# Filling six waits of TensorE with products of two constant tiles

**Profile.** The page is one execution under the profiler, slowest core; times in us unless marked ns, Lnnn a source line. Parts: engine busy times, 40 slices in busy tenths (PEclk is TensorE's granted clock), DMA queues, the critical chain, the costliest instruction groups (busy, mean ns, idle before and its releaser), DMA issues. The chain is left out here.

```text
span 1183.0 us, 38670 instructions
## 1 busy us (share of the span) xinstructions
PE 1018.6 (86%) x14219; PEld 805.1 (68%) x14222; DVE 744.7 (63%) x2776; ACT 745.8 (63%) x1789; POOL 475.0 (40%) x820
## 2 busy tenths in 40 slices
PE   4899999985876858886799999999999998887954
PEld 1688888844765547776578888888888887422433
DVE  3678888866687378875456565565565554464376
ACT  2688888852676437765267666666666664464467
POOL 1122222207452045555056565565655655112042
PEclk9899999998898779999799999999999999997989
DMA  2443333300000916652365455454454453000001
GB/s 68 125 109 80 80 80 80 80 2 1 1 1 1 346 48 199 200 192 76 96 159 129 127 134 131 119 138 126 124 136 123 130 132 80 28 0 0 1 1 37
DMA packets 71679, 109.87 MB, mean 93 GB/s; under 512 B 12512, under 2 KB 51360, under 8 KB 71424
## 3 DMA queue, kind: packets, MB, share of 16 engines
q1 hardware_dynamic: 69056, 103.06, 31.7%
q0 software_dynamic: 2496, 5.12, 1.6%
HBM read 92.79 MB, written 15.34 MB: 91 GB/s over the span
## 5 line engine op out<-in xcount | busy, mean ns | idle before, releaser
L1533 POOL TENSOR_TENSOR d_p<-d_p,d_rtotal 128x289 f32<-128x289 f32 x256 | 167.5, 665 | 168.3 <-DVE d_rtotal L1691 168.3
L1685 DVE CUSTOM_DVE_ANT_0 d_p<-bank,d_low 128x289 f32<-128x289 f32 x256 | 112.0, 438 | 114.7 <-PE bank L1576 114.7
L1650 ACT ACTIVATE d_p<-d_p,d_nmax 128x289 f32<-128x289 f32 x256 | 137.7, 538 | 57.2 <-DVE d_nmax L1685 51.1
L1699 DVE STREAM_TRANSPOSE d_pT<-d_p 128x320 f32<-128x320 f32 x256 | 128.5, 502 | 55.5 <-POOL d_p L1533 55.4
L1590 PE MATMUL bank<-d_pT,d_xr 32*128 32x128 f32 x5120 | 160.9, 275 | 0.0
L1576 PE MATMUL bank<-x_keyT,d_q 128*128 128x289 f32 x512 | 154.8, 423 | 2.5 <-DVE d_nmax L1685 1.3
L1590 PEld LDWEIGHTS bank<-d_pT,d_xr 32*128 32x128 f32 x5120 | 148.7, 187 | 9.0 <-issue 1.9
L438 ACT ACTIVATE a_p<-a_p,a_nmax 128x257 f32<-128x257 f32 x256 | 116.3, 506 | 30.9 <-DVE a_nmax L475 29.1
L475 DVE CUSTOM_DVE_ANT_0 a_p<-bank,a_low 128x257 f32<-128x257 f32 x256 | 93.8, 422 | 25.4 <-PE bank L388 23.4
L1576 PEld LDWEIGHTS bank<-x_keyT,d_q 128*128 128x128 f32 x512 | 81.9, 189 | 33.3 <-DVE d_nmax L1685 18.0
L1658 ACT ACTIVATE d_latent_part<-bank,x_affine 128x512 f32<-128x512 f32 x64 | 44.0, 687 | 80.0 <-PE bank L1590 80.0
(11 more groups left out here) (335 smaller groups left out, 2133.0 us busy)
## 6 DMA issues: line engine op xcount, KB each, us to landing
d_xr<-key_rows SPq DMA_DIRECT2D x256, 160.0 KB, 3.2
d_low<-mask_low SPq DMA_DIRECT2D x64, 144.5 KB, 3.4
a_ctT<-in_ctxT SPq DMA_DIRECT2D x64, 128.5 KB, 2.1
a_low<-mask_low SPq DMA_DIRECT2D x64, 128.5 KB, 3.0
c_ct<-in_ctx SPq DMA_DIRECT2D x32, 256.0 KB
key_rows<-c_ct SPq DMA_DIRECT2D x32, 256.0 KB
c_w<-in_L_ffn_w SPq DMA_DIRECT2D x8, 578.0 KB, 10.1
c_w<-expert_out SPq DMA_DIRECT2D x8, 256.0 KB, 4.3
```

Source lines behind the costliest of these rows:

```text
L1533: nc.gpsimd.tensor_tensor(p, p, rtotal[:, b % 2, g:g + 1].broadcast_to([128, KEYS]), ALU.mult).then_inc(normed, 1)
L1650: nc.scalar.activation(p, p, ACT.Exp, bias=nmax[:, b % 2, g:g + 1], scale=-1.0, accum_out=total[:, b % 2, g:g + 1]).then_inc(exp_made, 1)
L1685: nc.vector.tensor_tensor_reduce(P[:, b % 2, g, 0:KEYS], S[u % 2], low[:, b % 4, :], -1.0, 3.4e38, ALU.add, ALU.min, accum_out=nmax[:, b % ...
L1699: nc.vector.transpose(pT[:, b % 2, g, :], P[:, b % 2, g, :]).then_inc(turned, 1)
```

**Old kernel.**

| what | value |
|---|---|
| median of 3 runs | 1178.44 us (1175.52 to 1178.54) |
| the profiled execution's own time | 1184.76 us |
| its span in the trace | 1183.0 us |
| mean granted clock of TensorE | 0.951 |
| busy: TensorE, VectorE, ScalarE, GpSimd | 86%, 63%, 63%, 40% |

**Reference program.**

```python
x = x + cross_attention_0(layernorm(x), ctx)     # 16 heads
x = x + memory_attention_0(layernorm(x))
x = x + experts_0(layernorm(x))                  # 8 experts, each row goes to 2 of them
x = x + cross_attention_1(ctx, layernorm(x))     # 16 heads of 64
x = x + recurrent_1(x)
x = x + quantised_ffn_1(x)

def layernorm(x):
    return (x - mean(x)) / sqrt(var(x) + 1e-5)

def experts_0(x):                                # 2048 rows
    logits = x @ router_w + router_b
    gate = softmax over the two largest logits
    h = relu(x @ w1[e] + b1[e])                  # 128 -> 512
    y = h @ w2[e] + b2[e]                        # 512 -> 128
    return sum over the two experts of gate[e] * y
```

**Modification.** A helper `occupied` issues a number of products of `mean_w` with the identity tile into a bank of PSUM whose contents are no longer needed; nothing reads them and they signal nothing. It is called behind the last product of each normalisation (four times, 10 products), behind the products that look up the sorted table (9) and behind the last expert tile (28).

```diff
+def occupied(core, bank, turns):
+
+    for _ in range(turns):
+        core.nc.tensor.matmul(core.bank[:, bank, 0:128], core.mean_w[:], core.ident[:], start=True, stop=True)
...
@@ layernorm, TensorE
                 if s >= 1:
                     pe.wait_ge(squared, before + s)
                     nc.tensor.matmul(var[:, s - 1, :], core.mean_w[:], chunk(sq, s - 1), start=True, stop=True).then_inc(var_ready, 1)
+            occupied(core, 0, 10)
...
@@ experts_0, TensorE
             ins.then_inc(found_made, 1)
             pe.wait_ge(product_kept, 4)
             pe.wait_ge(rows_kept, NCH)
+            occupied(core, 0, 9)
             pe.wait_ge(found_kept, 1)
             pe.wait_ge(weights_made, 1)
             pe.wait_ge(we_loaded, E * 16)
...
             pe.wait_ge(diagonals, 4)
             pe.wait_ge(kept, UNITS + 1)
+            occupied(core, 0, 28)
             for c in range(NCH):
                 pe.wait_ge(parts_loaded[c], CHOICES * 16)
```

**Predicted.** Where the fills stand, TensorE's granted clock was taken to matter. Gains of 4 + 1.5 + 2 + 2.5 = 10 us, less some 0.7 us of late block ends, gave 1169 us, range 1165 to 1175.

**After the run.** New time over old: 0.9935, so faster.

The kernel takes 1170.03 us in the median of 4 runs (1166.29 to 1172.73), against 1178.49 us (1175.52 to 1178.94) before. The ratio of the runs is 0.9935 with a 95% interval of 0.9906 to 0.9965: 4 to 11 us less. It is estimated from the single runs, so it need not be the quotient of the medians (here 0.9928). The forecast was 1169 us, in a range from 1165 to 1175. One of the 19 runs of the kernel before that stand beside the last two experiments took 1484.98 us at a mean granted clock of 0.642, and the ratios leave it out.

The account below looks back on a forecast made before the run.

Parts of the forecast that it names:

- The fills cost almost nothing, since each ends before what TensorE waits for.: All six fills sit in TensorE's waits: direct cost about nothing, at most 0.3 us each at the block's end.
- Nothing is to be had behind the first two, where the clock stayed full.: Behind the first and second normalisations the clock stayed full, so the fills gain nothing there.
- About 4 us behind the third normalisation.: Router's 32 records fall from 6.97 to 3.5 us at full clock; with the next products, about 4 us move.
- 1.5 us for the first expert tiles.: The first two expert tiles, behind the table's fill of nine products, give about 1.5 us.
- 2 us for the mixing, as long as its transfers keep up.: Mixing behind the last tile runs its first 4 us at half clock; it gains 2 us if transfers keep up.
- 2.5 us behind the fourth normalisation.: Behind the fourth normalisation 16 records take 3.65 us and the products after are slow too: about 2.5 us gained.

Follow-up runs that it names:

- the last two experiments: Only the ten products behind the third normalisation, then only those behind the fourth, against the kernel before: 1174.41 us (ratio 0.9971) and 1176.99 us (0.9968).

**Why the prediction came out right in time, and where its terms were off.**

The main cause is TensorE's granted clock behind the fourth normalisation, and with less certainty behind the third. With the ten products behind these two alone the kernel gains 0.46% (0.20 to 0.71%) of the 0.65% (0.35 to 0.94%) that all six fills gain. With the fourth fill alone it gains 0.32% (0.12 to 0.52%), some 3.8 us. When the filling products had 8 columns in place of 128, with the same number of them in the same places, the clock behind the fourth normalisation was at half again and the time was that of before (ratio 1.0017, 0.9984 to 1.0049). Some 2 us of that time are lost behind the last expert tile, where the narrow products ended late.

- *The fills cost almost nothing, since each ends before what TensorE waits for.* Right. Behind a normalisation ten products took 2.4 us, and TensorE's next work began 0.30 us later behind the first three and 0.77 us later behind the fourth. The normalisation without an affine step, from its first product to the next stage, is 0.1 us longer with the fill (11.38 against 11.28 us behind the second). With the fills behind the first two alone the ratio is 1.0011 (0.9988 to 1.0035).
- *Nothing is to be had behind the first two, where the clock stayed full.* The time agrees, by the same run, but the reason was misread. Behind the second normalisation the granted clock was 0.71 in the trace of the kernel before: eight records took 5.06 us, and 3.67 with the fill. Behind the first it was full in that one trace, but four other kernels without a fill there show it at 0.50 to 0.62 (5.37 to 6.58 us for eight records, and 3.67 with the fill). With these two fills the third normalisation began some 2 us earlier than in those four kernels. With them alone over 1 us was lost again at the router (13.44 us to the counting of each expert's rows, against 12.07 to 12.30); why the time shows nothing of the rest stays open.
- *About 4 us behind the third normalisation.* In the trace of the whole change the stretch from the router to the counting of each expert's rows fell by 4.08 us, from 12.07 to 7.99. But in two further kernels with this fill the clock fell in the middle of the router's products all the same, and the stretch took 10.67 us, against 12.07 to 13.44 in the four traces without a fill there: 1.4 us under the shortest of them. The products that ran as the clock fell are the router's own, of 8 columns each, and with the filling products at 8 columns too the stretch took 10.71 us, as short as with wide ones in these two. Alone the wide fill is worth 0.29% (nothing to 0.63%). The step that failed here is that the clock, held across the gap, then stays: it did in one trace of three. The Trainium skill, in "TensorE: Matmul & The Clock Gate", section "What's actually happening", says that one and the same kernel shows a different number of slow products from run to run. The traces here fit that (7.99 and twice 10.67 us), but they are one each of three kernels.
- *1.5 us for the first expert tiles.* No gain is shown. From the counting to the second layer of the second tile the two traces have 26.84 and 26.49 us, the four other kernels without a fill behind the table 27.29 to 27.63. The nine products behind the table lookup raised the clock by 426 us into the execution, but TensorE then waited 1.32 and 1.46 us for the first two gathered tiles, and the clock was at 0.50 when the first tile's products ran (1.91 us for eight records, 1.06 at full clock). With the fills behind the table and the last tile alone that stretch took 27.65 us.
- *2 us for the mixing, as long as its transfers keep up.* They did not. At full clock TensorE waited 1.03 us for a transfer after the first chunk, and the time from the start of the mixing to the next normalisation went from 10.38 to 9.73 us. The transfers also landed 0.52 us earlier after the last tile, but between the traces without this fill that moment differs by as much (6.73 to 7.47 us). From the last tile to the normalisation the two kernels with the wide fill took 16.31 and 16.35 us, the five without one 16.95 to 17.48: 0.6 to 1.2 us.
- *2.5 us behind the fourth normalisation.* Right, 2.8 us: 9.08 to 6.29, and 6.29 and 6.30 us in the two other kernels with this fill.
- *What the forecast lacked:* the recurrent stage, over 400 us later, took 95.4 us up to the same products near its end in all three traces with that fill against 98.2 to 98.4 in four without it; the fifth without it had 95.9, and there the half clock behind the fourth normalisation ended earlier (7.87 us for that stretch). That the two go together is shown. What decides at which wait the clock falls stays open.

The time came out at 1170 us against a forecast of 1169, since two gains that were forecast too large (the tiles by at least 1.2 us, the mixing by 0.8 to 1.4) and one that is not always there (the router) stood against one that was not foreseen (2.9 us). That the sum is so near is luck; that the kernel is faster, and by the clock, is not.

The two traces differ by 10 us more than the medians. The largest part, the loop over the expert tiles at 119.96 us before and 110.91 after, is not the fills': it took 110.7 to 111.0 us in all six other kernels, with and without fills around it, and one of these (fills behind the first two normalisations alone) has the time of before. Why that one execution before was slower there, with 16 waits of ScalarE of 31.4 us together for TensorE and for a releaser that the profile does not name (`remote`), stays open.

**What to carry to other kernels.**

Filling a wait of TensorE pays where dense products follow it at half clock and nothing else would have limited them; look first at what those products will wait for at full clock (here the gathers took back what the fill behind the table might have given, and the transfers part of what the fill behind the last tile might have). Compare single stages over several traces before giving a gain to a change: here the two first traces differed by 18.5 us, 10 of which were not the change's. The same holds for where a clock is said to be full: behind the first normalisation one trace without a fill had it full and four had it at 0.50 to 0.62. And a product that stands in the wait is not enough as such; read from the granted clock whether it did its work.

**What was not expected of the hardware.**

- Products of 8 columns took as long as products of 128 in float32 (2.29 and 2.40 us for 20 records at full clock), and after them the clock was at 0.50 behind the fourth normalisation where after the wide ones it was at 1.00. Behind the last tile 56 records of 8 columns ran without a pause, and the clock fell to 0.50 in them (8.95 us); 56 of 128 columns took 6.42 us.
- The granted clock fell while TensorE was working without a pause: among the router's products of 8 columns, at about 406 us in two of the three kernels with the wide third fill (0.60 and 0.57 in windows in which PE was busy for 2.00 of 2.00 us).
- In the same wait of 3.19 us, over 400 us behind the nearest fill, the clock fell in some kernels and not in others: the four records behind it took 1.98 us in the three traces with the wide fourth fill and 3.68 to 3.78 us in the five without it.
